# First mixture of experts: every token through every expert, or tokens sorted by expert

## The chip, the cores and the metric

One NeuronCore of a Trainium2 chip. The metric is the device time of the whole program in microseconds (us); lower is better. Engines: PE (matmul), DVE (vector), ACT (activation), POOL (GpSimd), SP (which only issues transfers here).

## What is computed

32 sequences of 128 tokens with 128 features pass four stages: a differential cross attention (xa0), a block of causal self attention and a mixture of experts (sa, then m0), a second cross attention (xa1), and four layers of another mixture (m1). The stage at issue is m0:

```python
h = layernorm(x + o, g1, b1)
probs = softmax(h @ wg)                    # 8 experts
topv, topi = top_k(probs, 2); topv /= topv.sum(-1)
w = (topv[..., None] * one_hot(topi, 8)).sum(-2)
h1 = gelu(einsum('bsd,edf->ebsf', h, w1) + bb1)      # 128 -> 512, all 8 experts
y = einsum('ebsf,efd->ebsd', h1, w2) + bb2           # 512 -> 128
moe = einsum('ebsd,bse->bsd', y, w)                  # 6 of 8 weights are zero
x = x + layernorm(h + moe, g2, b2)
```

## The kernel before

All activations stay in SBUF (`X`, `H`: 128 tokens on the partitions, 32 blocks of 128 features). Every stage is a block of hand-ordered programs, one for each engine. An engine runs its own list in order; semaphores tie the lists together; between two stages all engines meet.

`attention` serves xa0 (32 steps of one sequence), sa and xa1 (16 steps of two sequences). Its lists are written by slot: in slot `p`, PE does the scores of step `p` and, for the row maxima, of step `p+1`, in four rounds (`bunch`); DVE takes the maxima of step `p+1` out of a PSUM pair of banks (`head_max`), splits them in two bf16 parts (`head_split`, which PE transposes in `maxima`), finishes the attention of step `p-1` and the norm of step `p-2` (`tail_*`), and begins step `p+3` (`head_stats`, `head_norm`); POOL spreads queries and keys over the heads (`queries`, `keys`) and makes the reciprocal roots (`head_rstd`, `tail_rstd`). PE's round `r+1` needs the bank that DVE's `head_max` of round `r` frees.

`mixture` serves m0 and m1. For m0 (`L=1`, `E=8`) it runs 64 steps: 8 chunks of 512 tokens by 8 experts. In a step PE does the first product of one expert (`psR`, 4 tiles of 3 fp32r passes) interleaved with the second product of the step before (`psY`, 4 tiles of 3 passes), ACT runs GELU twice on each tile (a float32 copy and the high part of a two-part float32r number), DVE subtracts for the low part (`hidden_low`), weighs the expert's output by the gate (`weigh_expert`), and POOL adds it up (`add_expert`). Routing (`route_pick`, `route_weigh`) is done once a chunk; gates reach the features' layout by a trip through DRAM (`gates_out`, `gate_in`). The second norm of the stage, and the addition to `X`, follow each chunk (`finish`, `finish_norm`, `affine`).

Of the kernel before, what the change touches and what calls it, by code (L numbers as in the profile page):

```python
# [16 lines left out]
F32R = mybir.dt.float32r  # L17
ALU = mybir.AluOpType
# [3 lines left out]
P = 128  # L22
# [57 lines left out]
def attention(nc, env, tag, NB, S, NS, causal, diff, norm, d):  # L80
# [9 lines left out]
    N = NB // nb  # L90
    JJ = 8 if diff else 4
# [5 lines left out]
    with ExitStack() as ctx:  # L97
# [44 lines left out]
        if norm:  # L142
            stats2 = sb("stats2", [P, nb, 6])
            mv2 = sb("mv2", [P, 2, nb, 2])
            veps2 = sb("veps2", [P, nb])
            rstd2 = sb("rstd2", [P, 2, nb])
        if diff:
# [60 lines left out]

        n_w = 1 + (0 if causal else 3) + (4 if diff else 0)
        n_c = 2 + (3 if causal else 0)  # L210

# [16 lines left out]
        def _(sp):  # L228
# [25 lines left out]
            if diff:  # L254
                sp.dma_start(X[:, 4:NB, :], d["x"][4:NB].rearrange("b t c -> t b c")).then_inc(x_rest, 16)
            if not causal:
                for n in range(2, N):
                    load_context(n)

        @block.gpsimd  # L260
        def _(pool):
            chain = Chain(pool, pool_chain)

# [7 lines left out]
            def add_bias(n):  # L271
# [3 lines left out]
                                        bo[:, :].unsqueeze(1).to_broadcast([P, nb, P]), ALU.add).then_inc(bo_added, 1)  # L275

# [31 lines left out]

            pool.wait_ge(c_in, 16 * n_c)
            if not causal:  # L310
                pool.wait_ge(w_in, 16 * n_w)
            for p in range(-3, N + 2):
                if has(p + 1):
                    queries(p + 1, 0)
                    queries(p + 1, 1)
                if norm and has(p - 2):
                    tail_rstd(p - 2)
                if has(p + 2):
# [7 lines left out]
                if not causal and has(p + 3):  # L326
                    add_bias(p + 3)

        @block.scalar
        def _(act):  # L330
# [38 lines left out]

            if diff:  # L370
# [3 lines left out]
            for p in range(-2, N + 2):  # L374
                if has(p):
                    exps(p, 0)
                    maxima(p, 1)
                if has(p + 2):
# [5 lines left out]
                if has(p + 2):  # L384
                    projections(p + 2)
                if has(p):
# [10 lines left out]
        def _(dve):  # L397
            chain = Chain(dve, dve_chain)

            def head_stats(n):  # L400
                if diff and n in (0, 4):
                    dve.wait_ge(x_rest if n else x_first, 16)
                for k in range(nb):
# [7 lines left out]
            def head_norm(n):  # L411
# [17 lines left out]
            def head_split(n, k):  # L429
# [5 lines left out]
                nc.vector.tensor_copy(to[:, :, 0:4], m4).then_inc(nm_high, 1)  # L435
# [57 lines left out]
            def tail_norm(n):  # L493
                dve.wait_ge(rstd2_ready, n + 1)
                for k in range(nb):
                    base = z[:, n % 2, k, :] if causal else X[:, nb * n + k, :]
                    to = base if causal else H[:, nb * n + k, :]
                    mm = nc.vector.tensor_scalar(to, base, mv2[:, n % 2, k, 0:1], rstd2[:, n % 2, k:k + 1],
                                                 ALU.subtract, ALU.mult)
# [3 lines left out]
            head_stats(0)  # L503
# [18 lines left out]
            for p in range(-3, N + 2):  # L522
# [954 lines left out]
```

## Time and profile before

| | |
|---|---|
| three runs | 2147.57 us median (2146.6 to 2149.64) |
| the profiled execution | 2144.86 us, of which the span from first to last instruction is 2143.1 us |
| mean granted TensorE clock | 0.964 |
| busy share PE / DVE / ACT / POOL | 94% / 77% / 68% / 46% |
| instructions | 43536 |
| data moved by DMA | 76.41 MB |

The stages follow one another: xa0 to about 390 us, sa to 642, m0 to 1052, xa1 to 1281, m1 to the end. Shares over the span mix stages with different limits, so they say little about one stage; the rows below are of stretches and of single instructions. A row of the timeline has the start in us, the length in us, the engine, the line, the operation, output<-inputs, form and count, and in brackets the engine's idle time before it and what ended that.

### The profile page before, as it was taken

The page shows a single profiled execution, that of the slowest core. Times are in us where ns is not written, and L with a number is a line of the kernel's source. Part 1 is how long each engine was busy: PE and PEld are TensorE (multiplying, and loading weights), DVE is VectorE, ACT ScalarE, POOL GpSimd, SP SyncE. Part 2 cuts the span into 40 slices and gives each one's busy share as a digit, 9 for nine tenths or more (in the row PEclk, how much of TensorE's full clock was granted, in tenths as well). Part 3 has the DMA queues.
Part 4 walks back from the last instruction along what each step waited for, and adds up shares of the span by engine and source line. Part 5 has one row for each costly group of instructions (what it writes and reads, how often), then busy time and mean ns, then how long its engine had stood idle before and what let it go on. Part 6 is the DMA issues. An engine that isn't in the chain of part 4 may idle for free. (4 is left out here: it accounts for less than half of the span.)

```text
span 2143.1 us, 43536 instructions
## 1 busy us (share of the span) xinstructions
PE 2012.8 (94%) x15392; PEld 1479.0 (69%) x15392; DVE 1649.0 (77%) x3905; ACT 1457.8 (68%) x2669; POOL 975.8 (46%) x1120
## 2 busy tenths in 40 slices
PE   6999999799986999999599978999999999999998
PEld 3555555466655888888466656778877887777776
DVE  4888887478857888888579957777877887787775
ACT  2666666155535888888356645778877887788886
POOL 3444443245530444434445432664465346544443
PEclk9999999699997999999789987999999999999999
DMA  2000000000003111111100002111121112111111
GB/s 58 8 8 8 8 8 2 18 3 3 2 2 112 45 45 51 45 45 45 33 13 12 9 12 70 61 50 45 50 60 52 43 60 60 41 40 40 51 53 57
DMA packets 64054, 76.41 MB, mean 36 GB/s; under 512 B 8864, under 2 KB 34592, under 8 KB 63840
## 3 DMA queue, kind: packets, MB, share of 16 engines
q1 hardware_dynamic: 63840, 73.63, 11.3%
q8 instruction: 125, 2.05, 0.4%
q14 instruction: 89, 0.73, 0.1%
HBM read 71.12 MB, written 2.49 MB: 34 GB/s over the span
## 5 line engine op out<-in xcount | busy, mean ns | idle before, releaser
L1157 DVE TENSOR_TENSOR m_hp<-m_h,m_hp 128x512 fp32r<-128x512 f32 x768 | 625.6, 830 | 227.2 <-ACT m_hp L1055 222.0
L967 POOL TENSOR_TENSOR m_yT<-m_yT,m_yg 128x512 f32<-128x512 f32 x152 | 241.8, 1591 | 485.1 <-DVE m_yg L1170 485.1
L1053 ACT ACTIVATE m_h<-m_psR,m_b1f 128x512 f32<-128x512 f32 x512 | 355.3, 694 | 154.8 <-PE m_psR L1286 124.2
L1055 ACT ACTIVATE m_hp<-m_psR,m_b1f 128x512 fp32r<-128x512 f32 x512 | 352.4, 688 | 0.0
L1284 PE MATMUL m_psR<-m_xe,m_ws 128*128 128x512 f32 x768 | 316.9, 413 | 0.0
L363 ACT ACTIVATE xa_E<-xa_psB 120x512 f32<-120x512 f32 x384 | 208.5, 595 | 145.1 <-PE xa_psB L628 145.1
L1284 PE MATMUL m_psY<-m_hp,m_ws 128*128 128x512 f32 x768 | 302.8, 394 | 2.3 <-DVE m_hp L1157 2.3
L1286 PE MATMUL m_psR<-m_xe,m_ws 128*128 128x512 f32 x768 | 304.5, 396 | 0.0
L1285 PE MATMUL m_psR<-m_xe,m_ws 128*128 128x512 f32 x768 | 303.5, 395 | 0.0
L1286 PE MATMUL m_psY<-m_hp,m_ws 128*128 128x512 f32 x768 | 302.9, 394 | 0.0
L1285 PE MATMUL m_psY<-m_hp,m_ws 128*128 128x512 f32 x768 | 300.7, 392 | 0.0
L425 DVE TENSOR_REDUCE xa_M<-xa_psA 128x4 f32<-128x480 f32 x384 | 233.2, 648 | 38.0 <-PE xa_psA L589 33.8
L589 PE MATMUL xa_psA<-xa_Kbd,xa_QK 32*128 32x480 f32 x768 | 229.3, 642 | 1.1 <-DVE xa_M L425 0.6
L619 PE MATMUL xa_psB<-xa_Qbd,xa_QK 32*120 32x512 f32 x768 | 223.0, 643 | 0.1
L1053 ACT ACTIVATE m_h<-m_psR,m_b 128x512 f32<-128x512 f32 x256 | 177.6, 694 | 47.2 <-PE m_psR L1286 21.0
L282 POOL TENSOR_TENSOR xa_Kbd<-xa_QK,xa_mask 128x480 f32<-128x480 f32 x96 | 94.7, 988 | 214.1 <-ACT xa_QK L344 214.1
L1055 ACT ACTIVATE m_hp<-m_psR,m_b 128x512 fp32r<-128x512 f32 x256 | 175.8, 687 | 0.0
L1284 PEld LDWEIGHTS m_psY<-m_hp,m_ws 128*128 128x128 f32 x768 | 143.9, 187 | 37.2 <-issue 2.5
L1286 PEld LDWEIGHTS m_psR<-m_xe,m_ws 128*128 128x128 f32 x768 | 145.0, 189 | 33.9
L1285 PEld LDWEIGHTS m_psY<-m_hp,m_ws 128*128 128x128 f32 x768 | 144.5, 188 | 34.5
L1286 PEld LDWEIGHTS m_psY<-m_hp,m_ws 128*128 128x128 f32 x768 | 144.3, 188 | 33.6
L1285 PEld LDWEIGHTS m_psR<-m_xe,m_ws 128*128 128x128 f32 x768 | 146.2, 190 | 27.6
(201 smaller groups left out, 3764.0 us busy)
## 6 DMA issues: line engine op xcount, KB each, us to landing
m_gs<-m_gd SPq DMA_DIRECT2D x192, 256.0 KB, 3.2
m_raw<-in_m_w SPq DMA_DIRECT2D x48, 256.0 KB, 3.8
out_x<-X SPq DMA_DIRECT2D x8, 256.0 KB, 3.7
xa_cx<-in_ctx SPq DMA_DIRECT2D x32, 60.0 KB, 1.8
xa_cx<-in_ctx SPq DMA_DIRECT2D x16, 120.0 KB, 2.2
xa_wT<-in_xa_w SPq DMA_DIRECT2D x2, 256.0 KB, 2.7
m_gd<-m_gT SPq DMA_DIRECT2D x32, 8.0 KB
X<-in_x SPq DMA_DIRECT2D x1, 256.0 KB, 2.8
```

The lines of the kernel that those rows point to most:

```text
L282: nc.gpsimd.tensor_tensor(Kbd[:, n % 2, k, :, :], QK[:, n % 3, o:o + S].unsqueeze(1).to_broadcast([P, 4, S]), mask[:, j:j + 4].unsqueeze(2 ...
L363: nc.scalar.activation(E[0:S, 2 * (rnd % 2) + a, :], psB[0:S, a, :], ACT.Exp).then_inc(e_ready, 1)
L425: nc.vector.tensor_reduce(M[:, rnd // 2, 4 * r:4 * r + 4], psA[:, a, 0:4 * S].rearrange("t (j s) -> t j s", j=4), AX.X, ALU.max, negate=Tr ...
L589: mm = nc.tensor.matmul(psA[:, a, 0:4 * S], QK[mine, n % 3, o:o + P], Kbd[mine, n % 2, k, :, :], start=True, stop=not causal)
L619: nc.tensor.matmul(psB[0:S, a, :], QK[mine, n % 3, o:o + S], Qbd[mine, n % 2, k, :, :], start=True, stop=False)
L967: tt(yT[:, k % 2, :], yT[:, k % 2, :], yg[:, e % 2, :], ALU.add).then_inc(y_summed, 1)
L1053: nc.scalar.activation(h32[:, f, :], psR[:, f, :], GELU, bias=bias)
L1055: nc.scalar.activation(hp[:, g % 2, HI, f, :], psR[:, f, :], GELU, bias=bias).then_inc(h_ready, 1)
L1157: nc.vector.tensor_tensor(hp[:, g % 2, LO, f, :], h32[:, f, :], hp[:, g % 2, HI, f, :], ALU.subtract).then_inc(hlo_ready, 1)
L1284: nc.tensor.matmul(out, stationary(HI), moving(HI), start=start, stop=False)
L1285: nc.tensor.matmul(out, stationary(LO), moving(HI), start=False, stop=False)
L1286: return nc.tensor.matmul(out, stationary(HI), moving(LO), start=False, stop=stop)
```

## The change

Sorting. During sa each token's two experts are found (`route_turn`, `route_logits`, `route_read`, `route_pick`), its place in a list for each expert is counted by triangular matmuls (`route_count`, `route_place`), and POOL writes the token's row of `H` to DRAM at both places by indirect DMA (`scatter`). A new stage `experts` (tag m0) then runs tiles of 512 sorted rows: 16 full tiles would hold 8192 rows, and 23 are run, as each expert's last tile may be part empty. Each tile loads 256 KB of rows and 1.05 MB of split weights from DRAM, the place and the expert being read from a table by SP (`value_load`), runs the same two products, and stores 256 KB. xa1 gathers both rows of each token by indirect DMA, weighs and adds them, and does the second norm (`gather`, `merge_sum`, `merge_rstd`, `merge_norm`, `merge_add`). During xa0 POOL splits the 16 weight matrices, SP writes them to DRAM, and SP zeroes the DRAM rows (`split_part`, `store_part`, `blank_rows`: 71 transfers of 256 KB). `mixture` remains for m1. sa's lists run three slots longer, xa1's begin four slots earlier.

In `attention` (after):

```diff
@@ DVE: norms and the split of the maxima, for all three attentions
-                    mm = nc.vector.tensor_scalar(to, X[:, nb * n + k, :], mv[:, n % 2, k, 0:1],
-                                                 rstd[:, n % 2, k:k + 1], ALU.subtract, ALU.mult)
+                    mm = nc.vector.scalar_tensor_tensor(to, X[:, nb * n + k, :], mv[:, n % 2, k, 0:1],
+                                                        rstd[:, n % 2, k:k + 1].to_broadcast([P, P]),
+                                                        ALU.subtract, ALU.mult)
-                nc.vector.tensor_copy(to[:, :, 0:4], m4).then_inc(nm_high, 1)
+                nc.vector.tensor_tensor(to[:, :, 0:4], m4, env.zero[:, 0:1].unsqueeze(2).to_broadcast([P, 4, 4]),
+                                        ALU.add).then_inc(nm_high, 1)
@@ DVE: the end of a slot
                 if has(p + 3):
                     head_norm(p + 3)
+                if route and has(p - 4):
+                    route_count(p - 4)
                 if has(p - 1):
                     tail_attT(p - 1)
+                if route and has(p - 3):
+                    route_read(p - 3)
                 if has(p + 1):
                     head_max(p + 1, 3)
+                if route and has(p - 4):
+                    route_place(p - 4)
+                if merge and has(p + 6):
+                    merge_sum(p + 6)
+                if route and has(p - 3):
+                    route_pick(p - 3)
@@ PE: before round 2, and after value_rows
+                if route and (has(p - 3) or has(p - 4)):
+                    route_turn(p - 3)
...
+                if route and has(p - 3):
+                    route_logits(p - 3)
...
+            def route_logits(n):
+                pe.wait_ge(hT_ready, n + 1)
+                after(pe, prefix_read, n)
...
@@ POOL: a slot
-            for p in range(-3, N + 2):
+            for p in range(FIRST, LAST):
                 if has(p + 1):
                     queries(p + 1, 0)
-                    queries(p + 1, 1)
+                if merge and has(p + 5):
+                    merge_rstd(p + 5)
                 if norm and has(p - 2):
                     tail_rstd(p - 2)
+                if has(p + 1):
+                    queries(p + 1, 1)
...
+                if route and has(p + 3):
+                    add_b2(p + 3)
+                if merge and has(p + 5):
+                    merge_add(p + 5)
+                if merge and has(p + 7):
+                    gather(p + 7)
+                if prep and 0 <= p < 2 * prep["w1"].shape[0]:
+                    split_part(p)
+                if route and has(p - 4):
+                    scatter(p - 4)
...
+            def scatter(n):
+                pool.wait_ge(pos_ready, n + 1)
+                for k in range(nb):
+                    for c in range(2):
+                        b = nb * n + k
+                        nc.gpsimd.indirect_dma_start(route["to"], bass.IndirectOffsetOnAxis(ap=env.pos[:, b, c:c + 1], axis=0),
+                                                     H[:, b, :], None).then_inc(env.scattered, 16)
```

`gather` is the same loop with source and target exchanged; `route_pick` is the routine of that name in `mixture` with one addition at its end (`kb`). In the new stage `experts`, which replaces the call of `mixture` for m0:

```diff
+            for t in range(T):                       # SP
+                if t + XB < T:
+                    load_rows(t + XB)
+                    load_weights(t + XB)
+                if t:
+                    store_rows(t - 1)
...
+            for t in range(T):                       # ACT
+                for f in range(FT):
+                    gelus(t, f)
+                    if f == 2 and t + 1 < T:
+                        high_part(t + 1)
...
+            for t in range(T + 1):                   # DVE
+                for f in range(FT):
+                    if t < T:
+                        hidden_low(t, f)
+                    if f == 1 and t > 1:
+                        outputs_read(t - 2)
+                    if f == 3 and t + 1 < T:
+                        low_part(t + 1)
+                if t > 0:
+                    outputs_biased(t - 1)
...
+            def step(t):                             # PE
+                if t < T:
+                    pe.wait_ge(w_in[t % WB], 16 * (t // WB + 1))
+                    pe.wait_ge(xhi_ready, t + 1)
+                    pe.wait_ge(xlo_ready, t + 1)
+                for f in range(FT):
+                    if t < T:
+                        after(pe, h_ready, FT * (t - 1) + f + 1)
+                        w1 = part(t, 0)
+                        three_passes(psR[:, f, :], lambda k: w1(k, f), lambda k: xe[:, t % 2, k, :], True,
+                                     True).then_inc(r_full, 1)
...
+                    if f == 0 and t > 1:
+                        back(t - 2)
+                    if f == 1 and t + 1 < T:
+                        rows_turned(t + 1)
```

The order of DVE's list at the end of a slot of sa, before (`head_norm` and `head_max` of round 3, then the next slot's `head_split` and `tail_add`):

```order
L417 TENSOR_SCALAR H<-X,sa_mv,sa_rstd 128x128
L463 COPY sa_attT<-sa_psT 128x256 [waits sa_y_ready,sa_att_transposed]
L425 TENSOR_REDUCE sa_M<-sa_psA 128x4 [waits sa_a_full] x2
L435 CAST sa_nM<-sa_M 128x4x4 [waits sa_m_transposed,sa_a_free]
L437 TENSOR_TENSOR sa_nM<-sa_M,sa_nM 128x4x4 [waits sa_nm_high]
L480 TENSOR_TENSOR sa_z<-H,sa_psT 128x256 [waits sa_h_done,sa_xn_ready,sa_y_ready]
```

And the same place after the change (`route_place` from L745, `route_pick` from L721):

```order
L736 TENSOR_TENSOR sa_rk<-sa_psT,base 128x16 [waits sa_hT_ready,sa_prefix_full]
...
L627 TENSOR_REDUCE sa_M<-sa_psA 128x4 [waits sa_a_full] x2
L745 TENSOR_TENSOR sa_t<-sa_k,sa_rk 128x16
L746 TENSOR_REDUCE sa_pf<-sa_t 128x2 [waits sa_dve_chain]
...
L751 TENSOR_TENSOR wab<-wab,sa_ew 128x2 [waits sa_dve_chain]
L721 TENSOR_REDUCE sa_m<-sa_lg 128x2 [waits sa_lg_ready]
...
L728 TENSOR_TENSOR sa_kb<-sa_k 128x16 [waits sa_prefix_full]
L637 TENSOR_TENSOR sa_nM<-sa_M,zero 128x4x4 [waits sa_m_transposed,sa_a_free]
```

Between the last maximum of a slot and the split that begins the next one, 21 small instructions now stand (8 of `route_place`, 13 of `route_pick`).

DVE's list over one tile of the new stage (L1849 `hidden_low`, L1845 `low_part` of the next tile, L1854 `outputs_biased`):

```order
L1849 TENSOR_TENSOR m_hp<-m_h,m_hp 128x512 [waits m0_h_ready] x2
L1861 COPY m_yr<-m_psZ 128x512 [waits m0_y_out0,m0_y_turned]
L1849 TENSOR_TENSOR m_hp<-m_h,m_hp 128x512 [waits m0_h_ready] x2
L1845 TENSOR_TENSOR m_xe<-m_psX,m_xe 128x512 [waits m0_xhi_ready]
L1854 TENSOR_SCALAR m_yT<-m_psY,m_ws 128x512 [waits m0_y_turned,m0_tile_done]
```

The next tile's `low_part` stands behind all four `hidden_low` of this tile; PE's first matmul of the next tile waits for it (`xlo_ready`).

## Rows read from the trace of the kernel before

**Rows 1.** Windows: us, busy PE, PEld, DVE, ACT, POOL, PEclk, DMA share, GB/s.

```profile
642.00:1030.00 388.00, 368.15 (x1653) 298.03 (x1654) 315.87 (x561) 325.63 (x527) 156.30 (x129) 0.97 0.18 55
...
148.00:158.63 10.63, 10.63 (x120) 6.20 (x119) 9.52 (x25) 6.84 (x16) 5.10 (x7) 1.00 0.03 7
...
508.74:522.51 13.77, 13.77 (x226) 9.26 (x220) 11.55 (x33) 7.03 (x15) 7.20 (x11) 1.00 0.01 3
...
1152.24:1164.19 11.95, 11.95 (x165) 8.01 (x160) 10.85 (x34) 7.51 (x17) 6.42 (x9) 1.00 0.04 12
```

The first is m0 without its ends; the others are one slot each of xa0, sa and xa1.

**Rows 2.** Timeline: first expert matmul of m0, and the first instruction of xa1.

```profile
662.32 0.78 PE L1284 MATMUL m_psR<-m_xe,m_ws 128*128 128x512 f32 x1
...
1053.54 0.49 DVE L404 BATCH_NORM_STATS2 xa_stats<-X 128x6 f32<-128x128 f32 x2 [6.26 <-PEq L64]
```

**Rows 3.** Timeline of one step of m0: PE, then ACT's GELU pair, then DVE.

```profile
1002.65 0.60 PE L1325 MATMUL m_psZ<-ident,m_yT 128*128 128x128 f32 x4
1003.00 0.48 PE L1284 MATMUL m_psR<-m_xe,m_ws 128*128 128x512 f32 x1
1003.55 0.39 PE L1286 MATMUL m_psR<-m_xe,m_ws 128*128 128x512 f32 x1
1003.78 0.40 PE L1284 MATMUL m_psY<-m_hp,m_ws 128*128 128x512 f32 x1
...
1003.98 0.69 ACT L1053 ACTIVATE m_h<-m_psR,m_b 128x512 f32<-128x512 f32 x1 [0.55 <-PE m_psR L1286]
1004.57 0.68 ACT L1055 ACTIVATE m_hp<-m_psR,m_b 128x512 fp32r<-128x512 f32 x1
...
1003.46 0.69 DVE L1157 TENSOR_TENSOR m_hp<-m_h,m_hp 128x512 fp32r<-128x512 f32 x1 [0.69 <-ACT m_hp L1055]
```

**Rows 4.** Windows around a fall and a return of the TensorE clock (columns as in Rows 1).

```profile
1039.40:1041.30 1.90, 0.00 (x0) 0.00 (x0) 0.75 (x1) 0.00 (x0) 1.54 (x2) 0.99 0.00 0
1041.30:1043.00 1.70, 1.11 (x4) 0.71 (x4) 0.26 (x1) 0.00 (x0) 0.24 (x1) 0.50 0.00 0
...
662.30:665.80 3.50, 3.50 (x10) 2.81 (x9) 3.03 (x6) 1.80 (x3) 0.00 (x0) 0.50 0.41 129
665.80:669.20 3.40, 3.40 (x18) 2.76 (x17) 2.02 (x4) 3.40 (x7) 0.00 (x0) 1.00 0.77 218
```

**Rows 5.** Timeline of m0's first routing on DVE: first and last of 13 instructions.

```profile
656.01 0.19 DVE L1143 TENSOR_REDUCE m_m<-m_lg 128x4 f32<-128x32 f32 x1
...
658.47 0.16 DVE L1148 TENSOR_TENSOR m_gap<-m_m 128x4 f32<-128x4 f32 x1
```

**Rows 6.** Timeline of sa, DVE: `head_max` of round 3, and the end of `head_split`.

```profile
508.74 1.29 DVE L425 TENSOR_REDUCE sa_M<-sa_psA 128x4 f32<-128x512 f32 x2
...
511.07 0.18 DVE L437 TENSOR_TENSOR sa_nM<-sa_M,sa_nM 128x16 bf16<-128x16 f32 x1
```

**Rows 7.** Timeline, PE: `maxima` in sa, and the 8 logit products of m0's first routing.

```profile
512.96 0.23 PE L667 MATMUL sa_psT<-identb,sa_nM 128*128 128x128 bf16 x1
...
653.90 1.85 PE L1257 MATMUL m_psH<-m_rw,m_xT 128*128 128x8 f32 x8 [8.35 <-DVE m_xe L1122]
```

**Rows 8.** What stands nearest to POOL's indirect DMA: SP issuing one, POOL's `queries`, xa1.

```profile
10.85 0.43 SPq L249 DMA_DIRECT2D xa_selm<-in_c_sel  x1
...
L291 POOL TENSOR_TENSOR xa_Qbd<-xa_QK,xa_mask 128x512 f32<-128x512 f32 x96 | 98.0, 1041 | 0.9 <-PE xa_psB L628 0.9
```

**Rows 9.** Timeline of xa1: its first matmul; POOL's `add_bias`; a DVE product of 128x128.

```profile
1062.57 0.66 PE L558 MATMUL xa_psS<-ident,xa_xn 128*128 128x128 f32 x2 [19.86 <-DVE xa_xn L417]
...
1152.24 0.73 POOL L274 TENSOR_TENSOR X<-X,xa_bo 128x256 f32<-128x256 f32 x1 [0.42 <-DVE xa_xn L417]
...
1156.73 0.29 DVE L448 TENSOR_TENSOR xa_att<-xa_psO,xa_rec 128x128 f32<-128x128 f32 x1
```

**Rows 10.** Timeline of xa0, DVE: two-input `head_split` beside a POOL instruction, and alone.

```profile
153.63 0.93 DVE L437 TENSOR_TENSOR xa_nM<-xa_M,xa_nM 128x16 bf16<-128x16 f32 x1
...
158.43 0.17 DVE L437 TENSOR_TENSOR xa_nM<-xa_M,xa_nM 128x16 bf16<-128x16 f32 x1
```

More of the change, by code:

```diff
@@ L90, in attention @@
     N = NB // nb
+    prep, route, merge = d.get("prep"), d.get("route"), d.get("merge")
     JJ = 8 if diff else 4
@@ L258, in _ @@
                     load_context(n)
+                    if prep and 4 <= n < 4 + n_parts:
+                        i = n - 4
+                        store_part(i)
+                        if i + 2 < n_parts:
+                            load_part(i + 2)
+                    if prep:
+                        blank_rows(n)
+            if prep:
+                sp.wait_ge(bias_out, 16)
+                sp.wait_ge(blanked, 16 * prep["rows"].shape[0])
+                for u in range(2):
+                    sp.wait_ge(part_out[u], 16 * (n_parts // 2))
         @block.gpsimd
@@ L368, in values_out, with route_turned, route_exp @@
                 nc.scalar.activation(OTs[:, k, :], psO[:, k, :], ACT.Copy).then_inc(ot_ready, 1)
+            def route_turned(n):
+                act.wait_ge(h_transposed, n + 1)
+                after(act, logits_full, n)
+                nc.scalar.activation(hT[:, :], psT[:, 0:QW], ACT.Copy).then_inc(hT_ready, 1)
+            def route_exp(n):
+                act.wait_ge(gap_ready, n + 1)
+                after(act, pos_ready, n)
+                nc.scalar.activation(ew[:, :], gap[:, :], ACT.Exp).then_inc(ew_ready, 1)
             if diff:
@@ L373, in _ @@
             act.wait_ge(setup_done, 1)
-            for p in range(-2, N + 2):
+            for p in range(-2, LAST):
                 if has(p):
@@ L504, in _, with merge_norm @@
+            def merge_norm(n):
+                dve.wait_ge(rstd3_ready, n + 1)
+                for k in range(nb):
+                    mm = nc.vector.tensor_scalar(zm[:, k, :], zm[:, k, :], mv3[:, k, 0:1], rstd3[:, k:k + 1],
+                                                 ALU.subtract, ALU.mult)
+                mm.then_inc(zm_ready, 1)
+            if not merge:
+                head_stats(0)
             nc.vector.memset(nM[:, :, :], 0.0)
@@ L521, in _ @@
             nc.vector.memset(Va[:, :, :, HD:HD + 1], 1.0).then_inc(setup_done, 1)
-            for p in range(-3, N + 2):
+            for p in range(FIRST, LAST):
                 if has(p):
@@ L537, in _ @@
                     tail_norm(p - 2)
-                if has(p + 3) and p > -3:
+                if merge and has(p + 5):
+                    merge_norm(p + 5)
+                if has(p + 3) and (p > -3 or merge):
                     head_stats(p + 3)
@@ L692, in _ @@
             pe.wait_ge(setup_done, 1)
-            for p in range(-2, N + 2):
+            if route:
+                pe.wait_ge(r_in, 16 * n_r)
+            for p in range(-2, LAST):
                 bunch(p, 0)
@@ L712, in _ @@
                     value_rows(p + 2)
+                if route and has(p - 3):
+                    route_logits(p - 3)
                 if has(p - 1):
@@ L1466 @@
     }
[L1467 removed]
+    arr.update({f"c_{n}": v for n, v in constants(np, NB, S).items()})
     arr = {n: np.ascontiguousarray(v) for n, v in arr.items()}
```

451 lines of the change are left out of this document (438 added, 13 removed).

## The prediction

> **What bounds the kernel now.** I read the busy shares by stretch first. In m0, the stage that is replaced, PE is busy 368.15 of 388.00 us at a clock of 0.97 [rows 1]: it is bound by matmuls, so fewer of them are worth time there. The three other windows of that view are one slot of each attention: PE is busy from end to end at full clock, while DVE works 9.52 of 10.63 us, 11.55 of 13.77 and 10.85 of 11.95 [rows 1]. So DVE has 1.1, 2.2 and 1.1 us to spare in a slot, and this is where the change puts its routing and merging. The timeline gives the stage's length: the first expert matmul starts at 662.32, xa1's first instruction at 1053.54 [rows 2], 391 us for 64 steps of 512 rows, 6.1 each.
>
> **The new stage.** It runs 23 tiles of 512 rows in place of 64. Were PE always busy, a tile would last as before: matmul starts lie 0.23 apart (1003.55, 1003.78), four transposes take 0.35 (1002.65 to 1003.00) [rows 3], so 24 x 0.23 + 2 x 0.35 = 6.2. But a tile's end is a chain. Before, a chunk served eight steps and its split was made long ahead; now each tile has its own split, and DVE's `low_part` of the next tile stands behind `hidden_low` of all four groups of this one. From a tile's first matmul: the last first-product matmul starts after 20 x 0.23 + 0.7 = 5.3 (transposes included) and lasts 0.39, 5.7; ACT has by then the copy for the next tile behind its third pair, so its last pair starts at some 6.1 and takes 0.69 + 0.68 (its second begins 0.59 after the first), 7.4; two DVE instructions of 0.69 follow [rows 3], 8.8. PE has then waited some 2.5 us.
>
> What such a wait does to the clock: after the last matmul before 1039.40 PE stood still for 1.90 us, and the next 1.70 us ran at 0.50; on return to dense work the window 662.30 to 665.80 ran at 0.50 (the 1.2 GHz level) and the next at 1.00 [rows 4]. So 2.5 us of wait in each tile may cost 3.5 us at half speed, which does 1.75 us less work. As the wait is near the shortest that went with a fall, I let some tiles escape and take 1.5: **10.3 us a tile**. The bounds are 8.8 (no fall) and 14.2 (PE's whole chain, 5.7 us of it, stays at half speed: 8.8 + 5.4). Transfers: a tile moves 1.57 MB; at 218 GB/s for a share of 0.77 [rows 4], 283 at full share, 5.6 us, which lies beside the tile. 23 x 10.3 = 237, with 5 for a first tile at low clock and 10 for the last tile's second product, turn, store and the meeting of engines (an estimate: 8.8 + a transfer's landing), 252 against 391: **-139**.
>
> **sa.** At a slot's end DVE gets 21 small instructions. The same kind in m0's first routing took 656.01 to 658.63 for 13 [rows 5], 0.20 each: 4.2, and 0.4 for two more. They stand between the last maximum (it starts at 508.74) and the split, which ends at 511.25 [rows 6]; PE's `maxima` need that at 512.96 [rows 7], so 1.7 of it is covered and PE is held 2.9. PE itself gets five count products, two transposes and two logit products. Eight logit products took 1.85 at half clock [rows 7], so 0.12 each at full: 0.6, 0.2 (half of 0.35 [rows 3]) and 0.2 to 0.3, together 1.1. `route_logits` also waits until DVE has read the counts, which comes after `head_norm`; PE's output projection stands behind it, and I charge the length of one maximum, 1.3 [rows 6]. 5.3 a slot; a check by DVE alone: 11.55 + 4.6 = 16.2 in place of 13.77 is a floor of 2.4. Bounds 2.4 and 5.3, and as PE now has gaps, 1.0 more for the clock (less than the 1.75 above, as these waits are split): 6.3 in 11 full slots, 69, and 5 for the partial ones: **+74**.
>
> **From sa to the first expert matmul.** It was 20 us (642 to 662.32). Now three slots of routing alone follow sa (at 4.6 of DVE each plus POOL's writes, 4 each), then the table and SP's reads of it, and only then the first load of 1.3 MB, 5 us by the rate above, and a split and two products for it: 42 in all, an estimate. **+22.**
>
> **POOL's indirect transfers.** The trace has none. From its nearest rows an issue may cost 0.43 (SP issuing a plain one) or 1.04 (POOL's costliest arithmetic here, `queries`) [rows 8]; I take 1.04, since POOL makes the addresses of 128 rows itself, and keep 0.43 and twice 1.04 for the range. In sa POOL has room (7.20 of 13.77 busy [rows 1]), so four writes cost nothing there; were that cover gone, 4.2 a slot.
>
> **xa1.** POOL gets four gathers, 4.2, and two products of the kind that took 0.73, 1.5: 6.42 + 5.7 = 12.1 a slot. DVE gets four products, two normalizing and two statistics instructions, at 0.29 [rows 9], 2.3: 10.85 + 2.3 = 13.2 [rows 1]. Both pass PE's 11.95; two more handovers between them at 0.42, as before `add_bias` [rows 9], make 14.0: 2.1 x 9 slots = 19, bounds 1.2 and 4.5. The first step waits for four leading slots of 5.7 and the first gather's landing and sums, some 10: the first matmul came 9.0 after the stage's start (1053.54 [rows 2], 1062.57 [rows 9]), and now comes some 33 later. Five slots that only merge lie in that. With 6 for the gathers that hold back the earliest full slots, **+58**.
>
> **xa0.** POOL's split of the weights adds two instructions of 128x512 in 16 slots, at least 2.1 us by `queries` [rows 8], PE and ACT nothing. DVE's two-input split took 0.93 beside a POOL instruction and 0.17 alone [rows 10]; one such meeting more in 16 slots, less the spare 1.1 in some: 16 x 0.5 = **+8**, bounds 0 and 16. SP's weight stores and blanks go on a queue that no engine of xa0 waits for: 0; were that wrong, the 71 blanks are 18.6 MB, 66 us at 283 GB/s, still inside xa0.
>
> The replaced DVE forms (a scalar operation by a two-input one) I take at 0. The Trainium skill, "SBUF — State Buffer", section "Who interferes with whom", speaks against that: a DVE instruction with two SBUF inputs contends with a POOL instruction that reads SBUF, so the new forms do not escape. The 0.93 against 0.17 agrees [rows 10]. The mechanism is a rival below.
>
> Sum: -139 + 74 + 22 + 58 + 8 = **+23**. The profiled execution took 2144.86 us, 2.7 below the median of 2147.57; on the median the sum gives 2171, rounded **2170**.
>
> **Rivals.**
> - *The sort pays.* The clock holds through a 2.5 us wait, or the wait is shorter, since ACT and DVE may catch up: 23 x 8.8 + 15 = 217, -174. DVE's routing falls in its own waits (floor 2.4, with clock 3.8 a slot): +42; indirect issues cost 0.43: xa1 +30, the passage +18, xa0 +2. Sum -82: **2065**. For: every term above was taken near its dear end. Against: a 1.90 us pause did bring the clock down [rows 4]. It decides once a tile takes under 9.3 us.
> - *The clock never returns in the tiles.* 23 x 14.2 + 15 = 342, -49; sum +113: **2260**. Against: work at half clock returned after 3.5 us [rows 4].
> - *Indirect issues cost 2.08.* xa1's POOL loop becomes 16.3: +4.3 x 9 = 38 and 17 at its start, sa +15, the passage +12: near +80 in place of the forecast's shares: **2250**.
> - *Loads are not ahead.* If the first tiles' 129 GB/s [rows 4] held throughout, 1.57 MB take 12.2: +44, **2214**.
> - *Two-input forms and POOL's work meet.* The routing's products wait for POOL's reads at 0.76 a meeting, two a slot: 1.5 x 11 = 16: **2187**.
>
> **How the numbers follow.** A measurement of this kernel can tell 0.2%, 4.3 us, from no change. The forecast gets 0.40; its own range is 2135 to 2205 (0.04 of its chance faster, 0.05 within 0.2%, 0.31 slower). The sort pays: 0.33, all faster. Clock down 0.08, dear issues 0.09, loads 0.04, meetings 0.06, all slower. Faster 0.37, same 0.05, slower 0.58. The range 2055 to 2255 takes in the forecast, the two middle rivals, dear issues and most of the first; it leaves out the clock's rival and a tail of the first, under 0.2.
>
> **What would show it.** In the new stage: the spacing of first-product matmuls from tile to tile (10.3; 8.8 or 14.2 for the rivals), PEclk over the stage (near 0.8), and PE's idle time before a tile's first matmul released by DVE's `low_part`. In sa: `head_max` 20.1 us apart in place of 13.77, and PE's `maxima` waiting for `head_split`. In xa1: a slot of 14.0, POOL's time per gather, the first matmul some 42 us after the stage's start. The forecast is wrong if tiles keep full clock, or if the slots of sa stay under 17 us.

## The result, and the profile after

The changed kernel took 2194.54 us (median of 4 runs, 2193.16 to 2199.32) against 2147.52 before: a ratio of 1.0218, 95% interval 1.0205 to 1.0231. It is 47 us slower; the forecast was 23. The profiled execution took 2195.22, its span 2193.4, 50 more than the span before. The program's stages meet at their ends, so the 50 can be split by marks that both traces have (us):

| piece, from mark to mark | before | after | change | forecast |
|---|---|---|---|---|
| xa0 and sa, to the last `head_split` of sa | 619.27 | 699.62 | +80.4 | +82 |
| from there to the first expert matmul | 43.1 | 75.8 | +32.7 | +22 |
| mixture, to DVE's first instruction of xa1 | 391.2 | 243.7 | -147.5 | -139 |
| xa1, to the first expert matmul of m1 | 252.5 | 336.8 | +84.3 | +58 |
| m1 | 837.0 | 837.6 | +0.5 | 0 |

The first piece and the third went as forecast or better; the passage and xa1 did not. First the profile's lines of the shares and of the clock, over the whole span, in 40 slices:

```profile
PE 1900.5 (87%) x14608; PEld 1358.4 (62%) x14608; DVE 1525.0 (70%) x4088; ACT 1260.3 (57%) x2372; POOL 1019.8 (46%) x1225
...
PE   6999999798888267773588995999999999999998
...
PEclk9999999599898578887589896999999999999999
```

And the clock line of the kernel before:

```profile
PEclk9999999699997999999789987999999999999999
```

PE was busy 94% before. The clock line shows that from slice 11 to slice 25 (the second half of sa, the new stage, xa1) it is seldom full any more.

**The tiles.** The timeline of PE around one start of a tile in the new stage, and DVE's end of the tile before it, after:

```profile
895.20 0.40 PE L1903 MATMUL m_psY<-m_hp,m_ws 128*128 128x512 f32 x1
898.04 0.47 PE L1901 MATMUL m_psR<-m_xe,m_ws 128*128 128x512 f32 x1 [2.44 <-DVE m_xe L1845]
...
908.74 0.77 PE L1901 MATMUL m_psR<-m_xe,m_ws 128*128 128x512 f32 x1 [2.43 <-DVE m_xe L1845]
909.30 0.63 PE L1902 MATMUL m_psR<-m_xe,m_ws 128*128 128x512 f32 x1
...
896.49 0.69 DVE L1849 TENSOR_TENSOR m_hp<-m_h,m_hp 128x512 fp32r<-128x512 f32 x1 [0.95 <-ACT m_hp L1825]
897.10 0.68 DVE L1845 TENSOR_TENSOR m_xe<-m_psX,m_xe 128x512 fp32r<-128x512 f32 x1
```

A window of the same stage (columns as in Rows 1):

```profile
800.00:930.00 130.00, 98.35 (x403) 76.09 (x402) 59.33 (x90) 68.38 (x114) 0.00 (x0) 0.88 0.45 150
```

PE waits 2.44 us for `low_part` (L1845), which stands behind the fourth `hidden_low` (L1849), and the matmuls after such a wait are 0.63 long, where they are 0.40 at full clock; the window's mean is 0.88. Tiles began at 775.40 (the first) and 1001.53 (the last): 22 tiles of 10.28. Sixteen took 10.5 to 10.7, four took 9.1, the first two 9.0 and 10.3. The wait is the same before the tiles of 9.1; their mean clock is 1.00, that of the sixteen 0.82 to 0.86.

**sa.** The timeline of one slot: DVE's last maximum, first and last routing instruction, the split; then PE's two waits, after:

```profile
576.95 1.29 DVE L627 TENSOR_REDUCE sa_M<-sa_psA 128x4 f32<-128x512 f32 x2 [1.09 <-PE sa_psA L896]
578.16 0.17 DVE L745 TENSOR_TENSOR sa_t<-sa_k,sa_rk 128x16 f32<-128x16 f32 x1
...
581.88 0.17 DVE L728 TENSOR_TENSOR sa_kb<-sa_k 128x16 bf16<-128x16 f32 x1
...
582.16 0.17 DVE L640 TENSOR_TENSOR sa_nM<-sa_M,sa_nM 128x16 bf16<-128x16 f32 x1
...
574.47 0.58 PE L1011 MATMUL sa_psT<-sa_rw,sa_hT 128*128 128x8 f32 x4 [1.67 <-DVE scratch L739]
...
582.84 0.22 PE L962 MATMUL sa_psT<-identb,sa_nM 128*128 128x128 bf16 x1 [1.60 <-DVE sa_z L683]
```

The 21 instructions take 3.9 us (578.16 to 582.05), and PE's `maxima` wait for the split behind them and for the `tail_add` (L683) right after it, as `route_logits` (L1011) waits for the count: the two waits that were forecast. By the spacing of `head_split` eight slots from 500.7 to 664.1 us took 18.6 to 22.4, 20.4 in the mean. By the window 480 to 690 that is shown with the experiments, PE stands idle 2.9 us of such a slot.

**xa1.** Timeline of the stage's start (DVE's first instruction, POOL's first gather, PE's first matmul), then of one slot of POOL from `add_bias` to `add_bias`, after:

```profile
1019.05 0.17 DVE L787 MEMSET xa_nM<- 128x128 uint32 x1 [4.21 <-PEq L65]
...
1026.75 0.98 POOL L404 DMA_INDIRECT xa_ya<-rows,pos  x1 [272.42 <-DMA xa_gm<-in_m_g]
...
1057.11 0.66 PE L853 MATMUL xa_psS<-ident,xa_xn 128*128 128x128 f32 x2 [43.00 <-DVE xa_xn L618]
...
1191.54 0.72 POOL L432 TENSOR_TENSOR X<-X,xa_bo 128x256 f32<-128x256 f32 x1 [0.49 <-DVE xa_xn L618]
1192.22 0.73 POOL L418 TENSOR_TENSOR xa_zm<-xa_zm,xa_gm 128x256 f32<-128x256 f32 x1
...
1193.92 1.02 POOL L404 DMA_INDIRECT xa_ya<-rows,pos  x1 [0.16 <-issue]
1195.25 0.96 POOL L404 DMA_INDIRECT xa_ya<-rows,pos  x1 [0.30 <-issue]
...
1207.50 0.72 POOL L432 TENSOR_TENSOR X<-X,xa_bo 128x256 f32<-128x256 f32 x1 [0.49 <-DVE xa_xn L618]
```

And the window of nine slots:

```profile
1107.00:1250.00 143.00, 128.48 (x1424) 83.41 (x1414) 120.50 (x409) 69.15 (x146) 111.22 (x151) 0.88 0.09 24
```

`add_bias` comes every 15.96 us, where it came every 11.95 [rows 1]. A gather is 0.94 to 1.02 on POOL, near the 1.04 taken for it, but 0.30 of idle time stands before the next one, so four of them hold POOL for 5.1, not 4.2. No engine is busy through: in 143 us PE worked 128 at a clock of 0.88, DVE 120.5, POOL 111. So what sets this slot can't be read from shares, and the experiments ask.

### The profile page after: what moved, and what is told of

Read it like the earlier page. It is cut to its first block and busy times, and to the rows that moved or that the text cites. A ratio compares the mean times of both kernels' runs of the same rounds, so it can differ in the third digit from the quotient of the medians.

```text
span 2193.4 us, 42264 instructions
## 1 busy us (share of the span) xinstructions
PE 1900.5 (87%) x14608; PEld 1358.4 (62%) x14608; DVE 1525.0 (70%) x4088; ACT 1260.3 (57%) x2372; POOL 1019.8 (46%) x1225
## 5 line engine op out<-in xcount | busy, mean ns | idle before, releaser
L1496 DVE TENSOR_TENSOR m_hp<-m_h,m_hp 128x512 fp32r<-128x512 f32 x512 | 405.0, 801 | 174.5 <-ACT m_hp L1394 171.6
L1306 POOL TENSOR_TENSOR m_yT<-m_yT,m_yg 128x512 f32<-128x512 f32 x96 | 145.8, 1518 | 267.2 <-DVE m_yg L1509 267.2
L1623 PE MATMUL m_psR<-m_xe,m_ws 128*128 128x512 f32 x512 | 212.4, 415 | 0.0
L1625 PE MATMUL m_psR<-m_xe,m_ws 128*128 128x512 f32 x512 | 203.3, 397 | 0.0
L1624 PE MATMUL m_psR<-m_xe,m_ws 128*128 128x512 f32 x512 | 202.0, 395 | 0.0
L1623 PE MATMUL m_psY<-m_hp,m_ws 128*128 128x512 f32 x512 | 201.8, 394 | 0.0
L1625 PE MATMUL m_psY<-m_hp,m_ws 128*128 128x512 f32 x512 | 201.3, 393 | 0.0
L1624 PE MATMUL m_psY<-m_hp,m_ws 128*128 128x512 f32 x512 | 201.0, 393 | 0.0
L404 POOL DMA_INDIRECT xa_ya<-rows,pos x64 | 61.9, 967 | 289.6 <-DMA xa_gm<-in_m_g 272.4
L1849 DVE TENSOR_TENSOR m_hp<-m_h,m_hp 128x512 fp32r<-128x512 f32 x92 | 63.7, 692 | 132.6 <-ACT m_hp L1825 132.5
L923 PEld LDWEIGHTS xa_psB<-xa_nMT,xa_selm 32*120 32x120 bf16 x1536 | 87.2, 134 | 101.3 <-issue 90.9
L548 ACT ACTIVATE sa_E<-sa_psB 128x512 f32<-128x512 f32 x128 | 69.5, 595 | 139.1 <-PE sa_psB L923 139.1
L627 DVE TENSOR_REDUCE sa_M<-sa_psA 128x4 f32<-128x512 f32 x128 | 82.4, 685 | 64.2 <-PE sa_psA L896 64.2
L952 PE MATMUL xa_psO<-xa_E,xa_Va 120*32 120x256 f32 (+1 forms) x2048 | 127.0, 345 | 0.0
L1823 ACT ACTIVATE m_h<-m_psR,m_ws 128x512 f32<-128x512 f32 x92 | 63.5, 690 | 110.0 <-PE m_psR L1903 109.7
```

Of the source, the lines that this page charges most:

```text
L548: nc.scalar.activation(E[0:S, 2 * (rnd % 2) + a, :], psB[0:S, a, :], ACT.Exp).then_inc(e_ready, 1)
L627: nc.vector.tensor_reduce(M[:, rnd // 2, 4 * r:4 * r + 4], psA[:, a, 0:4 * S].rearrange("t (j s) -> t j s", j=4), AX.X, ALU.max, negate=Tr ...
L952: mm = nc.tensor.matmul(psO[QUAD * j:QUAD * j + QUAD, k, o:o + w], Va[0:S, n % 3, h, :], E[0:S, 2 * (rnd % 2) + a, w * i:w * i + w], start ...
L1306: tt(yT[:, k % 2, :], yT[:, k % 2, :], yg[:, e % 2, :], ALU.add).then_inc(y_summed, 1)
L1496: nc.vector.tensor_tensor(hp[:, g % 2, LO, f, :], h32[:, f, :], hp[:, g % 2, HI, f, :], ALU.subtract).then_inc(hlo_ready, 1)
L1623: nc.tensor.matmul(out, stationary(HI), moving(HI), start=start, stop=False)
```

## The experiments

Times are of one run, or of four where an interval stands. Where single runs are compared, the stage's own marks in the two traces decide.

**The tile's wait.** Two kernels move the split of the next tile's rows; nothing is left out.

```diff
-                    if f == 3 and t + 1 < T:                 # DVE, both kernels (f == 2 in the first, f == 1 in the second)
+                    if f == 2 and t + 1 < T:
                         low_part(t + 1)
-                    if f == 2 and t + 1 < T:                 # ACT, the second kernel only
+                    if f == 1 and t + 1 < T:
                         high_part(t + 1)
```

> One line moved: DVE makes the low part of the next tile's rows after the third hidden_low instead of after the fourth. Theory A (PE's 2.4 us wait at each tile's start is for low_part standing behind the last hidden_low, and the wait costs the clock as well): low_part ends 1.8 us earlier, PE's wait falls to 0.6, the clock holds, a tile takes 7.2 instead of 10.3; 23 x 3.1 = 71 less than the changed kernel's 2194.5, near 2123. Rival B (a tile is bound by its transfers or by ACT, and the wait only shows who comes last): tiles stay above 9, at most 20 us gained.

> Both halves of the split of the next tile's rows (ACT's high part and DVE's low part) come after the second of a tile's four groups. Theory A: PE's wait is gone altogether, a tile is PE's 6.3 plus little, 6.7; 23 x 3.6 = 83 less than 2194.5, near 2111. Rival B: transfers of 1.57 MB a tile bind at 8 or more and it comes out as the kernel with only low_part moved, or slower than that, since ACT now waits for the transposes before its third pair.

Measured: 2137.95 with `low_part` moved, tiles of 7.58, a wait of 0.8; 2125.54 (2124.55 to 2132.18) with both moved, tiles of 7.33, 0.9903 of the kernel before, interval 0.9877 to 0.9929. The gains are 57 and 69 us where 71 and 83 were expected. Rival B falls: a line's place was worth 57 us, and the changed kernel with the second edit is 1% faster than the one before. The 0.6 that were missing to the expected 6.7 are one more wait of the same kind, in the second kernel's timeline of PE:

```profile
880.81 0.40 PE L1903 MATMUL m_psY<-m_hp,m_ws 128*128 128x512 f32 x1
881.86 0.66 PE L1916 MATMUL m_psZ<-ident,m_yT 128*128 128x128 f32 x4 [0.65 <-DVE m_yT L1854]
```

PE's turn of the finished tile (L1916) waits for `outputs_biased` (L1854). Turned a group later:

```diff
-                    if f == 0 and t > 1:                     # PE, step
-                        back(t - 2)
                     if f == 1 and t + 1 < T:
                         rows_turned(t + 1)
+                    if f == 1 and t > 1:
+                        back(t - 2)
...
-                    if f == 1 and t > 1:                     # DVE
+                    if f == 2 and t > 1:
                         outputs_read(t - 2)
```

> On top of the kernel with both split halves after the second group (2125.5): PE turns a finished tile's output back one group later, and DVE reads it one group later. Theory A (of the 7.33 us a tile that are left, 1.05 is PE waiting at that turn for DVE's outputs_biased, and the rest is PE's own work): a tile falls to 6.4, 23 x 0.9 = 21 less, near 2105. Rival B (ACT with 5.5 us of work a tile, or the transfers with 0.60 of a tile, come up as the bound): tiles stay at 7 or more, under 8 us gained.

Measured: 2108.15, tiles of 6.46. The window of this kernel shows PE busy throughout at full clock, with transfers at 0.75 of their time:

```profile
800.00:900.00 100.00, 100.00 (x499) 82.75 (x498) 70.97 (x109) 85.91 (x140) 0.00 (x0) 1.00 0.75 243
```

**What the wait costs through the clock.** Back to the changed kernel, with PE kept at work while it waits:

```diff
                 if t > 0:
                     mm.then_inc(tile_done, 1)
+                if 1 < t < T:
+                    pe.wait_ge(yr_ready, t - 1)
+                    for k in range(8):
+                        nc.tensor.matmul(psZ[:, :], w1(HI, 0), xe[:, t % 2, HI, :], start=True, stop=True)
```

> The changed kernel with one addition: at the end of each tile PE does 8 matmuls on old data, whose result nobody reads, while it waits for low_part; nothing else moves. Theory A (the wait of 2.4 us costs the tile twice, by its length and by the clock that falls in it): 8 x 0.23 = 1.8 of the wait is filled, the clock holds, and every tile takes 9.1, as only some did; 23 x 1.2 = 27 less than 2194.5, near 2167. Rival B (the tiles of 10.7 differ from those of 9.1 by their transfers): no change.

Measured: 2176.0. From the fourth tile on all took 9.13, the clock of 130 us of the stage is 1.00 where it was 0.88, and the stage's first matmuls, first to last tile, span 204.6 us instead of 226.1. The timeline of one wait, and the window:

```profile
902.71 2.03 PE L1947 MATMUL m_psZ<-m_xe,m_ws 128*128 128x512 f32 x8
905.30 0.47 PE L1901 MATMUL m_psR<-m_xe,m_ws 128*128 128x512 f32 x1 [0.57 <-DVE m_xe L1845]
```

```profile
800.00:930.00 130.00, 121.86 (x571) 95.91 (x570) 66.30 (x101) 77.95 (x130) 0.00 (x0) 1.00 0.51 171
```

Work that nobody needs made the kernel faster by 18 us; the tile still ends by `low_part`, 0.57 after PE. So of the 10.28 about 1.2 was the clock and about 2.4 the wait itself.

**sa: POOL's indirect writes.** They are replaced by plain ones from SP, to fixed places:

```diff
-                if route and has(p - 4):                     # POOL
-                    scatter(p - 4)
...
+            for n in range(N):                               # SP, sa only
+                sp.wait_ge(pos_ready, n + 1)
+                for k in range(nb):
+                    for c in range(2):
+                        b = nb * n + k
+                        at = (2 * b + c) * P
+                        sp.dma_start(route["to"][at:at + P, :], H[:, b, :]).then_inc(env.scattered, 16)
```

> Leaves out that rows go to the sorted places: sa's four indirect writes a step are four plain transfers to fixed places, issued by SP. Theory A (in sa POOL's writes are covered; DVE's routing at the slot's end sets the slot): slots stay at 20 us, and only the last writes after sa get 5 us shorter: 2189. Rival B (POOL's writes hold back queries and the reciprocal roots, and the slot with them): a slot loses 2 us or more, 2165 or less.

Measured: 2182.05, 7 less than theory A expected. Slots of sa as before (18.6 to 22.4), its last split at 698.02 instead of 699.62: POOL's writes are covered in the slots. But from there to the first expert matmul it takes 64.6 instead of 75.8, 11 less and not 5. The timeline of POOL and DVE in the changed kernel shows what fell away:

```profile
753.37 0.96 POOL L395 DMA_INDIRECT rows<-H,pos  x1 [0.30 <-issue]
763.30 0.17 DVE L1868 TENSOR_TENSOR m_cnt<-base,lay 128x8 f32<-128x8 f32 x1 [14.28 <-PEq L65]
768.01 0.36 SPq L1784 DMA_DIRECT2D m_xin<-rows  x1
...
775.40 0.79 PE L1901 MATMUL m_psR<-m_xe,m_ws 128*128 128x512 f32 x1 [3.58 <-DMA m_ws<-parts]
```

DVE's routing had ended at 749.0; POOL still issued writes until 754.3, and the stage could end only when they had landed, at 755.6 (2.2 after the last issue). Then comes a term that neither theory had: POOL's DRAIN, the instruction that ends its list before the engines meet. Two views of the line at which sa's lists end, in the changed kernel and then in this one (shortest/median/longest in ns, start in us):

```profile
L1063 POOLq DRAIN  x1: 5275/5275/5275, 755.8 to 755.8; - x1
...
L1069 POOLq DRAIN  x1: 38/38/38, 748.5 to 748.5; - x1
```

It takes 5.3 us at the end of a stage in which POOL issued indirect transfers, and 0.04 here, where SP wrote. Why isn't shown.

A second mark splits the passage: POOL's last output of sa (`tail_affine`), in the timelines of the kernel before and of the changed one:

```profile
641.87 0.72 POOL L306 TENSOR_TENSOR H<-sa_z,sa_gb 128x256 f32<-128x256 f32 x1
...
734.88 0.72 POOL L470 TENSOR_TENSOR H<-sa_z,sa_gb 128x256 f32<-128x256 f32 x1
```

From sa's last split to the end of this instruction it is 23.3 us before and 36.0 after, and from there to the first expert matmul 19.7 before, 39.8 after, and 30.6 with plain writes.

**sa: where DVE's instructions stand.** On top of the kernel of 2125.54:

```diff
+                if route and has(p - 4):                     # after tail_stats, before head_max(p + 1, 1)
+                    route_pick(p - 4)
...
+                if route and has(p - 4):
+                    route_count(p - 4)
                 if has(p + 3):
                     head_norm(p + 3)
-                if route and has(p - 4):
-                    route_count(p - 4)
...
+                if route and has(p - 4):
+                    route_place(p - 4)
                 if has(p + 1):
                     head_max(p + 1, 3)
-                if route and has(p - 4):
-                    route_place(p - 4)
...
-                if route and has(p - 3):
-                    route_pick(p - 3)
```

(ACT's `route_exp` moves to just before `route_turned`, since it needs what `route_pick` makes.)

> On top of the same kernel (2125.5): in sa DVE does route_count before head_norm, route_place before the last maximum, and route_pick a slot later, between the statistics and the second maximum; nothing is left out. Theory A (the slot of 20 us is set by where DVE's 21 instructions stand: between the last maximum and the split that PE waits for, and by the late count that route_logits waits for; the clock falls in these waits): a slot falls to 17, 12 x 3 = 36 less, near 2090. Rival B (the amount of DVE's work sets the slot, wherever it stands): at most 10 us gained.

Measured: 2102.69, slots of 17.7; the first expert matmul comes at 745.95 instead of 772.46. So the place was worth 26.5 us, 22.5 of them before the last split, less than the 36 that were expected. The windows of sa in the changed kernel and in this one:

```profile
480.00:690.00 210.00, 180.16 (x2428) 117.85 (x2428) 148.65 (x605) 79.26 (x179) 119.80 (x151) 0.90 0.04 14
```

```profile
480.00:660.00 180.00, 163.44 (x2331) 116.04 (x2323) 156.69 (x578) 77.05 (x173) 115.95 (x145) 0.99 0.05 16
```

The clock is back at 0.99, and DVE now works 156.7 of 180 us: 15.4 of a slot of 17.7. Theory A held for the waits; what is left is amount, but not of DVE alone. PE works 163.4 of the 180 us, 16.1 a slot where it was 13.77 [rows 1], and waits 1.6 for DVE. The new place has a price too: 29 of the 240 routing instructions in this window take 0.31 to 1.00 us where the others take 0.17 in the median, some 1.6 us of DVE's 15.4 (an estimate from their sum). In the changed kernel none of 250, in its window, takes over 0.19.

**xa1: the gathers, and the order.** Three kernels. The first replaces POOL's gathers by plain transfers from SP (the changed kernel with `gather` on SP, from fixed rows, as above for the writes). The second is on top of the kernel of 2125.54:

```diff
+                if merge and has(p + 5):                     # DVE, after tail_stats, before head_max(p + 1, 1)
+                    merge_sum(p + 5)
...
-                if merge and has(p + 5):                     # DVE: from before head_stats to after head_norm
-                    merge_norm(p + 5)
...
-                if merge and has(p + 6):                     # DVE, end of the slot
-                    merge_sum(p + 6)
...
-                if merge and has(p + 5):                     # POOL: from before tail_rstd to before head_rstd
-                    merge_rstd(p + 5)
```

and the third, on top of the same kernel, has both edits.

> Leaves out that rows come from the sorted places: xa1's four indirect gathers a step are four plain transfers of fixed rows, issued by SP, so POOL's loop of 16.0 us a slot loses 5.1. Theory A (xa1's slot is POOL's loop: its instructions one after another and two waits for DVE): a slot falls to 13.2, DVE's floor, 10 x 2.7 = 27, and the leading slots give 10 more: 2158. Rival B (DVE's two-input sums and norms set the slot): it stays near 15 and the total above 2180.

> On top of the same kernel (2125.5): in xa1 DVE does merge_sum not at the slot's end but between the statistics and the second maximum, and merge_norm after head_norm; POOL makes merge_rstd just before head_rstd. Theory A (as with the plain gathers, where the slot did not fall: merge_sum waits for POOL and holds back the split that PE's maxima need, and the clock falls in that wait): a slot falls from 16.0 to 14.2, 10 x 1.8 = 18 less, near 2107. Rival B (with indirect gathers POOL's loop of 13.9 us of work and its waits sets the slot at 16): within 4 us of 2125.5.

> Leaves out that rows come from the sorted places. The fourth cell for xa1: plain gathers by SP and merge_sum away from the slot's end. A slot took 16.0 with both as the change has them, 17.1 with plain gathers alone and 15.2 with the new order alone. Theory A (two limits of nearly the same length: POOL's loop with the gathers, 14.9, and the split held back by merge_sum, with the clock): with both gone a slot is DVE's 13.5 to 14.0. Rival B (POOL's gathers cost nothing in the slot, the order alone did it): 15.0 to 15.5 again.

Measured: 2184.85, 2120.72 and 2087.19. The marks of xa1, from its first `head_split` to its last (183.9 before), and the mean of eight slots in the middle, the third to the tenth:

| | `merge_sum` at the slot's end | `merge_sum` moved |
|---|---|---|
| gathers on POOL | 225.5, slots of 15.8 | 225.0, slots of 15.3 |
| plain gathers on SP | 237.4, slots of 17.0 | 209.9, slots of 14.2 |

How far such a mark moves by itself, the kernels say whose xa1 is that of the changed kernel: 224.4 to 230.0. So the order alone gains nothing that these marks can tell, and the plain gathers alone lose 7 or more. The 10 and the 5 us by which these kernels came out faster lie outside the slots. With plain gathers the first matmul comes 12 us sooner after the stage's start, and the time from the last split to m1 is 47.0 instead of 52.1. The latter is again POOL's DRAIN, in the changed kernel and in the one with plain gathers (both figures hold 0.7 of POOL's last root, which still runs):

```profile
L1063 POOLq DRAIN  x1: 6037/6037/6037, 1323.2 to 1323.2; - x1
...
L1073 POOLq DRAIN  x1: 796/796/796, 1318.3 to 1318.3; - x1
```

For the first kernel theory A falls; of rival B the total came out, but the slot grew where it should have stayed near 15. Its timeline shows the second limit, DVE first and then PE:

```profile
1186.60 1.30 DVE L770 SCALAR_TENSOR_TENSOR xa_zm<-xa_ya,wab,H 128x128 f32<-128x128 f32 x2 [0.87 <-POOL X L432]
...
1190.13 0.27 PE L972 MATMUL xa_psT<-identb,xa_nM 128*128 128x128 bf16 x1 [2.33 <-DVE X L693]
```

Its window of eight slots shows the clock:

```profile
1120.00:1256.00 136.00, 117.72 (x1248) 76.42 (x1249) 106.18 (x363) 60.95 (x129) 69.64 (x104) 0.80 0.07 20
```

`merge_sum` waits for POOL's `merge_add`, and PE's `maxima` wait 2.33 us for the split and the `tail_add` behind `merge_sum`; in each slot the clock falls, to 0.80 in the mean, where it was 0.88 with the gathers on POOL, in whose nine slots this wait comes five times. With the order alone no engine is full: POOL works 91.7 of 110 us and stands 7.5 more between gathers, PE works 99.0 and DVE 97.1. That the gathers hold this slot back is shown by the fourth cell: with both edits the clock is 1.00 and DVE works 105.3 of 110 us:

```profile
1050.00:1160.00 110.00, 99.01 (x1104) 65.00 (x1105) 97.07 (x323) 53.61 (x115) 91.73 (x123) 0.94 0.10 27
```

```profile
1050.00:1160.00 110.00, 102.93 (x1227) 67.70 (x1224) 105.30 (x348) 58.22 (x124) 68.48 (x102) 1.00 0.08 22
```

The first is of the order alone, the second of both.

**The replaced forms.** On top of the kernel of 2125.54 the two norms are `tensor_scalar` again and the high part of the maxima `tensor_copy`.

> On top of the same kernel (2125.5): the three replaced DVE forms (two norms and the high part of the maxima) are again what they were in the kernel before. The prediction's value: nothing, within 5 us. Rival (two-input forms meet POOL's reads): 10 us or more faster. The other side (the old forms keep POOL's indirect transfers waiting): POOL's 0.97 us an issue gets longer, and sa and xa1 are slower by 10 or more.

Measured: 2137.76, 12 slower, all of it in sa (last split at 710.03 instead of 697.80; in all kernels with the changed kernel's sa it lies between 696.9 and 699.6). POOL's indirect writes took 0.99 in both kernels (mean of those between 480 and 690 us), so the reason that was written down for this side falls; what the traces show is a clock of 0.85 in that stretch instead of 0.90:

```profile
480.00:690.00 210.00, 181.00 (x2294) 117.42 (x2293) 137.40 (x567) 75.57 (x170) 112.07 (x142) 0.85 0.04 13
```

PE's wait before `maxima` is 1.2 us or more in each of these slots, where in the kernel of 2125.54 it is 0.6 in three of ten and 1.6 in the others. Why isn't settled. Two-input instructions do meet POOL's, in the kernel with sa's new order for one, where `route_pick` now runs beside `queries`; the timeline of POOL, then DVE:

```profile
594.36 1.03 POOL L455 TENSOR_TENSOR sa_Qbd<-sa_QK,sa_mask 128x512 f32<-128x512 f32 x1
...
594.54 0.88 DVE L722 TENSOR_TENSOR sa_t<-sa_l,sa_m 128x16 f32<-128x16 f32 x1
595.46 0.18 DVE L723 TENSOR_TENSOR sa_t<-sa_t,sa_rank 128x16 f32<-128x16 f32 x1
```

The instruction beside POOL's takes 0.88, the like one after it 0.18. The Trainium skill ("SBUF — State Buffer", "Who interferes with whom") has the rule that a DVE instruction with two inputs in SBUF contends with a POOL instruction that reads SBUF; these rows agree. But the old forms are no way out of it here.

**All edits together.**

> Nothing left out: the changed kernel with both split halves after the second group, the output turned a group later, and the new orders of sa and xa1. If the stages are independent the gains add: 2125.5 - 17.4 - 22.8 - 4.8 = 2080.5, 3.1% under the kernel before. If one of them only moved a wait into the next stage: 2090 or more.

> As the kernel with all four edits, and the three DVE instructions that make a token's two weights are done once after sa's last step instead of in each slot, nothing left out. Theory A (in the new order DVE's amount of work sets sa's slot of 17.7): 0.6 a slot less in 12 slots, 7 less than that kernel. Rival B (PE or POOL sets it by now): within 3 us.

For the second kernel `route_place` keeps its first five instructions, ACT writes the exponentials of all steps into one buffer, and the last step is followed by the three instructions over all 32 blocks. Measured: 2071.97 (2071.67 to 2072.3), 0.9646 of before, interval 0.9630 to 0.9662; and 2068.43 (2065.75 to 2069.8), 0.9626, interval 0.9610 to 0.9642. The gains add, with 8 us more than their sum, and the 8 lie in xa1: from its first instruction to m1 it took 336.1 in the common base, but 341.0 with sa's new order alone and 338.8 with the turn alone, in code that neither touches, and such losses don't recur here (329.2). The weights done once shorten sa's slot by 0.46 (17.73 to 17.27; theory A had 0.6) and the whole by 3.5, between the two theories' values.

## Why the prediction was wrong, point by point

The side was right and the time inside the range, but the size was half of what came: +23 against +47.

- **The tile: right, mechanism and number.** Forecast 10.3, measured 10.28: PE waits for `low_part` (2.44 against 2.5), and most waits cost the clock while some are spared. The filled wait shows both halves. "The sort pays" is out by its own point of decision (9.3 a tile); what it needed was one line of DVE's list elsewhere. The stage's ends were 7 us, not 15, and this, not the tile, made -147.5 out of -139.
- **sa and xa0: the sum right to the last split, partly by luck.** +80.4 against +82, slots of 20.4 against 20.1, by the waits that were named. The terms of the 6.6 that a slot got longer are off, and cancel: PE waits 2.9 (4.2 forecast) and works 2.3 longer in the new order, where the clock holds (1.1 forecast); the rest, some 1.4 by this estimate, is the clock (1.0 forecast). POOL's writes are covered in the slots, as forecast.
- **The passage: +32.7 for +22, and the step that failed lies in the sa term.** The 22 counts from sa's last output (642): from there it is 39.8 against 42 forecast, +20.1. POOL's writes were charged there, 4 in each of three slots; they cost 9.2 (39.8 against 30.6), though the 5.3 of the DRAIN was not foreseen. What the forecast put at next to nothing is the time from sa's last split to that last output, +12.7: its "5 for the partial ones" is used up by sa's first four slots (+4.6). The new order of sa's list takes 4 of the 12.7 away (35.5 to 31.4); the rest is not taken apart.
- **xa1: the step that failed, +84.3 for +58.** The term "2.1 x 9 slots" (19) and the 6 beside it should have been 50 us: first matmul to last split takes 246.6 instead of 196.4, 41.6 of the difference behind the first split and 8.6 before it. The sum per slot took the longest of POOL's work (12.1) and DVE's (13.2) and two handovers. As amounts both are nearly right: the window of nine slots gives 12.4 and 13.4 in 15.9. POOL's was short of `merge_rstd` and of the 0.30 before each issue. But the main fault is the form of the sum: DVE's 13.2 was counted as an amount, though the same text had found for sa that it is the place that counts. `merge_sum` stands at the same spot as sa's routing, between the last maximum and the split, and it waits for POOL there besides, so that POOL's loop, DVE's sum and PE's clock make one chain. With its place changed and the gathers off POOL, a slot is 14.2, near the forecast's 14.0, and DVE works 13.6 of it. The stage's start was 29 to the first matmul (33 forecast), 7.7 of it POOL waiting for the stage's last constant before its first gather (1019.05 to 1026.75), which the forecast didn't have. The last 5 us, from the last split to m1, are POOL's DRAIN: 52.1 against 47.1 before, and 47.0 and 47.1 in the two kernels with plain gathers.
- **Dear issues** (2.08) is out: 0.97 and 0.30. (Its time was too high as well: its 38 stands for the forecast's 19 and was added to it; put right, the sum is some 2234.) **Loads not ahead** is out: tiles of 6.46 are fed. **Two-input forms** is out for the changed kernel, where no routing instruction of sa between 480 and 690 us takes over 0.19; the meetings came with the new order. **The clock never returns** is out: it returned in every tile.

## What to carry to other kernels

Count not only how much work an engine gets but between which two of its instructions: work between the last input and the product that another engine waits for is paid in full, and once more through the clock if that engine is PE. A sum of busy time is a floor, and of two limits of nearly the same length, as in xa1, both must be removed before either shows. A sum can come out right with terms that are off, as in sa: only the experiments tell. When a large saving (here 147 us) comes out as a loss, look for waits of 1 to 3 us that recur in every step: such places in three stages, moved, turned +2.2% into -3.5%.

## What the runs showed of the hardware that was not expected

POOL's indirect transfer of 128 rows takes 0.97 us of POOL, with 0.30 idle before the next: 1.27 apiece. A stage in which POOL issued such transfers ends with a DRAIN of POOL that holds all engines some 5.3 us (5.28 against 0.04 in sa; in xa1 5 us later to m1 than without). Taking work off an engine made slots slower: with POOL's 5.1 us a slot gone, xa1's slots took 17.0 instead of 15.8, with one wait of 2.33 before PE's `maxima` in each slot and a clock of 0.80 instead of 0.88, though the stage as a whole got 8 us shorter by its two ends. And useless matmuls in a wait of 2.4 us gained 18 us over the whole kernel.
